# GpSimd's low parts of w2 wait for both low parts of batch 0

## The diff under test

GpSimd waits, before its first low part of w2, until both `first_low_part` calls of VectorE have been counted in `part_lo_s` (DC is 2). No call is moved on any engine.

```diff
@@ -718,6 +718,7 @@
             pool.memset(k_stack[:].bitcast(F32), 1.0).then_inc(stack_zero, 1)
             pool.memset(zeros[:], 0.0).then_inc(zeros_set, 1)
             ln_power(1)
+            pool.wait_ge(part_lo_s, DC)
             for k in range(0, 2):
                 w2_raw_low(k)
             for k in range(0, 2):
```

## The program it belongs to

```
q, k, v = h @ Wq.T, h @ Wk.T, h @ Wv.T          # h = layernorm(x)
q, k = rope(q), rope(k)
mem_out = (elu(q)+1) @ memory / denom           # memory = (elu(k)+1).T @ v, for each head
attn = softmax(q @ k.T / 4) @ v
x = x + (g * mem_out + (1 - g) * attn) @ Wo.T   # g = sigmoid(gate)
hidden = silu(h2 @ W1.T) * (h2 @ W3.T)          # h2 = layernorm(x)
x = x + fwht(hidden) @ W2.T                     # Walsh-Hadamard transform over 1024
```

## Baseline

| what | value |
|---|---|
| time, median of 3 runs | 187.69 us (186.14 to 187.72) |
| the profiled execution's own time | 187.91 us |
| its span | 186.1 us |
| PE busy | 176.3 us (95%) |
| DVE busy | 150.1 us (81%) |
| ACT busy | 97.4 us (52%) |
| POOL busy | 87.0 us (47%) |
| PE's share of the chain that ended last | 77% |

### Its profile

The page is one execution under the profiler, slowest core; times in us unless marked ns, Lnnn a source line. Parts: engine busy times, 40 slices in busy tenths (PEclk is TensorE's granted clock), DMA queues, the critical chain, the costliest instruction groups (busy, mean ns, idle before and its releaser), DMA issues.

```text
span 186.1 us, 4047 instructions
## 1 busy us (share of the span) xinstructions
PE 176.3 (95%) x1462; PEld 156.9 (84%) x1462; DVE 150.1 (81%) x319; ACT 97.4 (52%) x195; POOL 87.0 (47%) x83
## 2 busy tenths in 40 slices
PE   6995999987999999999999999999999999999993
PEld 3494799965976898799799989979979998999992
DVE  7699789999999999898798889879866389845451
ACT  3541782784386667656275537655443682233260
POOL 8659069991686222951456507142230332413352
PEclk9999699999999999999999999999999999999999
DMA  5997450605105004200600321023000010000001
GB/s 158 323 393 273 117 135 1 173 4 146 32 4 149 27 0 104 79 4 4 170 2 4 100 80 48 12 77 103 0 4 0 4 56 5 0 4 28 30 0 56
DMA packets 12767, 13.53 MB, mean 73 GB/s; under 512 B 1516, under 2 KB 11980, under 8 KB 12748
## 3 DMA queue, kind: packets, MB, share of 16 engines
q1 hardware_dynamic: 11356, 12.10, 21.5%
q10 hardware_dynamic: 1392, 1.19, 2.3%
HBM read 5.71 MB, written 1.05 MB: 36 GB/s over the span
## 4 chain that ended last, share of the span: by engine, by line
PE 77%; SPq 7%; DVE 5%; DMA 5%; issue 3%; ACT 1%; POOL 1%; DVEq 0%; POOLq 0%; ACTq 0%
PE score_bank L1289 10%; PE exp_bank L1208 8%; PE score_bank L1189 8%; PE down_bank L1311 8%; SPq L296 5%; PE pv_bank L1223 5%; PE exp_bank L1289 5%; PE score_bank L1293 5%; DMA k_stack<-part_lo 5%; PE score_bank L1342 4%; PE down_bank L1315 4%; PE pv_bank L1267 3%; PE misc_bank L1255 3%; PE exp_bank L1293 2%; PE misc_bank L1160 2%
## 5 line engine op out<-in xcount | busy, mean ns | idle before, releaser
L690 POOL TENSOR_TENSOR hid_lo<-wide_raw,hid_hi 128x256 fp32r<-128x256 f32 x32 | 23.7, 748 | 59.8 <-ACT hid_hi L435 59.8
L831 DVE TENSOR_REDUCE rowmax_pad<-score_bank 128x2 f32<-128x512 f32 x64 | 42.5, 685 | 7.4 <-PE score_bank L1189 6.7
L405 ACT ACTIVATE prob<-exp_bank 128x512 f32<-128x512 f32 x48 | 27.2, 598 | 9.4 <-PE exp_bank L1208 7.9
L1189 PE MATMUL score_bank<-k_stack,q_stack 128*128 128x256 f32 x128 | 25.5, 293 | 0.6 <-DMA k_stack<-part_lo 0.3
L1208 PE MATMUL exp_bank<-q_stack,k_stack 128*128 128x256 f32 x128 | 25.3, 296 | 0.2 <-ACT prob L405 0.2
L1189 PEld LDWEIGHTS score_bank<-k_stack,q_stack 128*128 128x128 f32 x128 | 19.2, 189 | 2.3 <-DMA k_stack<-part_lo 1.2
L1289 PE MATMUL score_bank<-h2T_hi,w_hi 128*128 128x256 f32 x80 | 21.1, 287 | 0.0
L435 ACT ACTIVATE hid_hi<-wide_raw 128x256 fp32r<-128x256 f32 x32 | 13.0, 414 | 14.4 <-DVE wide_raw L945 7.0
L1289 PE MATMUL score_bank<-h2T_hi,w_lo 128*128 128x256 f32 x80 | 20.5, 279 | 0.0
L1208 PEld LDWEIGHTS exp_bank<-q_stack,k_stack 128*128 128x128 f32 x128 | 19.1, 189 | 1.7 <-issue 0.8
L1311 PE MATMUL down_bank<-w_hi,hid_hi 128*128 128x256 f32 x64 | 17.0, 288 | 0.0
(11 more groups left out here) (147 smaller groups left out, 451.9 us busy)
## 6 DMA issues: line engine op xcount, KB each, us to landing
q_stack<-part_hi SPq DMA_DIRECT2D x16, 128.0 KB
k_stack<-part_hi SPq DMA_DIRECT2D x14, 128.0 KB
xs<-in_x SPq DMA_DIRECT2D x4, 256.0 KB, 3.1
prob<-in_w2T SPq DMA_DIRECT2D x1, 1024.0 KB, 9.3
wide_raw<-in_w1T SPq DMA_DIRECT2D x1, 1024.0 KB, 11.3
wide_raw<-in_w3T SPq DMA_DIRECT2D x1, 1024.0 KB, 12.6
q_stack<-part_lo SPq DMA_DIRECT2D x8, 128.0 KB
out_y<-xs SPq DMA_DIRECT2D x8, 128.0 KB, 1.8
```

What stands on the lines that cost most here:

```text
L405: act.activation(prob_of(n), exp_bank[n % 2][:], ACT.Exp, scale=SCALE).then_inc(prob_s, 1)
L690: pool.tensor_tensor(hid_lo[:, n % 3, :], ffn_work[n % 3], hid_hi[:, n % 3, :].bitcast(F32), ALU.subtract).then_inc(hid_lo_s, 1)
L831: dve.tensor_reduce(rowmax[g % 2][:, h, :], score_bank[n % 2][:], AX.X, ALU.max).then_inc(rowmax_s, 1)
L1189: mm = pe.matmul(bank[:, tt, :], q_stack[:, h, tt * P:tt * P + P], k_stack[:, h, :], start=True, stop=True)
```

## On the chip

Slower: a run takes 2.6% more time than it did.

The kernel with the wait takes 192.14 us (191.7 to 192.68), the kernel before 187.58 us in the runs beside it: +4.56 us, a ratio of 1.0262 with a 95% interval of 1.022 to 1.0303. The profiled execution has a span of 190.8 us against 186.1 us, so +4.7 us. The profiled execution of the kernel before is one of its slower ones: it took 187.91 us at a mean granted clock of 0.991, where most other executions of this kernel had 0.997 to 1.00.

What follows compares the result with a forecast made beforehand. TensorE, 95% busy and taking calls in fixed order, was taken to bound the kernel; 1.35 us for later low products + 1.3 us low clock - 0.3 us absorbed = +2.35 us, so 190.1 us, range 188.6 to 191.4 us.

Steps and rivals of the forecast that it cites:

- The direction: Whole kernel: slower by over 1% with chance 0.68, within 1% 0.27, faster by over 1% 0.05.
- the path through TensorE: TensorE's fixed order: batch 0's first score stands behind eight products reading GpSimd's low parts, moving from 24.23 to nearly 26.9 us.
- VectorE alone in the stretch: VectorE without GpSimd beside it: sum 0.7 us, xn 0.75 us, low parts ending near 16.0 and 19.6 us.
- the gain doesn't help: VectorE's earlier results are worth nothing, since the low products on TensorE block the score.
- The mis-sized term: start of the low products: TensorE's first low products: two GpSimd operations of 1.38 us bring them to 22.35 instead of 21.00 us, costing 1.35 us.
- The mis-sized term: low clock: TensorE after some 5 us idle: low clock for about 4 us over products that ran at full clock, 1.3 us more.
- a low clock after 2.3 us of idle time: TensorE before the change: a shorter idle of 2.3 us already brought granted clock 0.50, so low clock was expected again.
- The absorbed part: Later stages follow TensorE's order and shift with it; 0.3 us counted as absorbed.
- The rivals: Follow-up alternatives: GpSimd's queue 7 us later costs time by itself, or the clock costs nothing beyond late start; no chances given.
- GpSimd's later queue costs time: Follow-up rival on GpSimd: its whole queue starting 7 us later costs time by itself; no chance given.
- The forecast's own way not to be slower: Clock comes back at once and later stacks, whose transfers start earlier, absorb the remaining 1.35 us, leaving 187.7 us.

Runs made afterwards that it cites:

- the first four experiments: Changed kernel with keep_clock(7), 190.05 us; with wait for one low part, 186.82 us; with ready work first, 191.63 us; kernel before with keep_clock(4), 187.55 us.

## Afterwards

### Why the prediction was wrong

190.1 us was forecast, with a range up to 191.4 us, and 192.14 us was measured. The direction and the path through TensorE held. What failed is the sum of +2.35 us: 1.35 us for the late start of the low products, 1.3 us for low clock, less 0.3 us absorbed. All three terms were too favourable.

- **Main cause.** TensorE takes its calls in a fixed order, and batch 0's scores stand behind products of w2's first low parts. The wait made those products begin at 23.45 us instead of 21.00, and TensorE's 5.78 us of idle time ahead of them brought the granted clock of 0.50 over the work that follows. With the kernel before changed in nothing but TensorE's start (longer filler, start at 23.83 us, full clock) the time was 189.62 us; with about the same start reached by idling (24.31 us) it was 192.31 us, the time of the changed kernel again. With the wait kept and the filler lengthened, so that the clock stayed at 1.00, the time was 190.05 instead of 192.14 us, though the products began 0.57 us later. So roughly 2.5 of the 4.56 us are late start and 2.1 us low clock.
- **VectorE alone in the stretch.** Forecast: sum 0.7 us, xn 0.75 us, low parts done near 16.0 and 19.6 us. Measured: 0.68, 0.73, 16.06 and 19.92 us. This step was right, and so was the step that the gain doesn't help: VectorE's first row maximum of batch 0's scores waited 7.9 us for TensorE.
- **The mis-sized term: start of the low products.** The forecast took two GpSimd operations of 1.38 us, ready at 22.35 us, a cost of 1.35 us. The first took 2.18 us, where the same form takes 1.27 us alone, and VectorE's features (1.22 us from 19.84, not slowed) had begun 0.16 us ahead of it on the port that the two engines share (see below). That is 0.64 us for the pair; the start itself came 0.4 us later, of which 0.3 us is an earlier offset (the first sum at 13.52 against 13.22 us). The cost was 2.45 us. Features stand right behind the call that ends the wait, so the wait moved the contention from one pair of operations to the next. This was in the order of VectorE's calls and wasn't put into the sum.
- **The mis-sized term: low clock.** Forecast: 1.3 us, with some 4 us at low clock. Measured: low clock over all work from 23.45 us to just ahead of score 1 at 29.73 us, some 6 us. The work from the low products to score 0 takes 5.06 instead of 3.23 us, and from score 0 to score 1 1.22 instead of 0.70: together 2.35 us. The forecast also took this work as having run at full clock before. In the profile of before the first eight low products had not: they took 1.58 us, against 0.94 us in the executions at full clock. And a low clock after 2.3 us of idle time, from which the forecast argued, is not what this kernel always shows: with two more calls of filler the same 2.26 us of idle time stood at the same place, and the granted clock stayed at 1.00.
- **The absorbed part.** 0.3 us was counted as absorbed. Score 1 comes 4.80 us later and the span ends 4.7 us later: next to nothing was absorbed. The kernel before with two lengths of filler, both at full clock, agrees: with the products 2.43 us later the profiled execution took 2.22 us longer.
- **The rivals.** That GpSimd's later queue costs time found no support: with its first operations 2.45 us later (wait for one low part only) the time was 186.82 us, a ratio of 0.9997, and with them as early as before but TensorE late and idle the loss was there (192.31 us). The forecast's own way not to be slower, that the clock comes back at once and the rest is absorbed (187.7 us), failed on both counts.

The sum with the measured sizes is 2.45 + 2.35 = 4.80 us, against 4.7 us of span and 4.56 us of time. It is counted from the profile of before, which ran at a mean clock of 0.991. From an execution at full clock, with a start near 20.0 us by my estimate, the products come about 3.4 us later. Between that start and 21.40 us, where they begin with four calls of filler, the time of executions at full clock rose by only 0.4 us (medians 187.0 and 187.4 us). So about 1 us of that delay may be absorbed; no run shows where.

The sharing between VectorE and GpSimd can be read against the Trainium skill, page "SBUF — State Buffer", section "SBUF: two separate sides": the two engines share a port pair, and when a VectorE operation has two inputs in SBUF and the GpSimd operation reads SBUF too, whichever starts first holds the pair for its whole instruction. VectorE's sum and its features both have two inputs in SBUF. The traces agree in both directions: before, VectorE's sum began 0.04 us after a GpSimd operation of 1.29 us and took 1.80 instead of 0.68 us; after, GpSimd's operation began 0.16 us after the features and took 2.18 instead of 1.27 us.

### What to carry to other kernels

When a wait removes contention, follow both sides: what the freed engine gains is worth only what somebody waits for, and what the held engine produces may be needed sooner than its start suggests. Look at what the freed engine does right behind the call that releases the wait, since the contention may just move there.

Where the engine that bounds the span idles for several microseconds, price the work behind the gap by rows at the lower clock, and give the length of the low clock a range: it covered some 6 us of work in the changed kernel, and under 4 us in the kernel before made to idle ahead of the same products. Count little absorption where that engine is 95% busy. Look first at the clock of the profiled execution itself: where it dipped, its rows are no full-clock baseline.

### What the runs showed of the hardware

- Idle time of TensorE costs a second time. The same 16 products took 1.88 us (0.94 + 0.94) after filler and 3.60 us (1.89 + 1.71) after idling, in two kernels that differ in the length of the filler and one wait of TensorE. The Trainium skill, page "TensorE: Matmul & The Clock Gate", section "Part 1: The HAM clock gate (the "warmup" mystery)", states that the gate knows only half and full rate; the stretches agree, with 0.50 and 1.00 and values between only where a change of level falls inside the stretch.
- Idle time doesn't bring the lower level every time. In the profile of the kernel before, 2.26 us of idle time ahead of batch 1's transposes were followed by 0.50 from 19.5 to 21 us; with four calls of filler the same 2.26 us were followed by 1.00. In the changed kernel with seven calls of filler, 2.27 us of idle time ahead of the low products were followed by 1.00 too.
- The clock isn't the same in every execution of one kernel. In 19 executions of the kernel before that ran beside the first four experiments, the mean clock over the span was 0.997 to 1.00 in 14 and 0.988 to 0.991 in five, as it was in its profile above (0.991). The 14 have a median of 187.0 us, the five of 187.73 us. The changed kernel had 0.980 to 0.982 in all its executions. With four calls of filler in the kernel before, seven executions at 1.00 took 187.04 to 188.13 us and three at 0.988 to 0.991 took 189.19 to 189.31 us, medians of 187.43 and 189.22 us. So an execution at the lower mean clock took 0.7 us longer in one kernel and 1.8 us in the other; where its clock dipped is known for the profiled one alone.
- A GpSimd operation of one form took 1.26 to 2.25 us, depending on VectorE: with the wait for one low part, all four ran beside VectorE and took 7.25 us together instead of 5.53.
